# Sums of squares per head: head mask stationary in four column tiles instead of squares stationary

## The diff under test

Groups two to eight: the mask, padded to 32 columns (`head_w`), is stationary, and the squares move. Each of the four token tiles writes its own 32 rows of bank 0, heads on the partitions and tokens along the row; the two halves of the channels accumulate. VectorE copies the 128x128 block out of PSUM with the scaling by 1/16 and the epsilon (`sums_copy`), and TensorE transposes it (`sums_turn`) for `newton`, which then has one link less. Group one keeps the old form (`first_squares`). From the second pass of the loop on, both halves of the squares stand together, ahead of the first q projection; in the first pass they stay apart. VectorE makes `head_w` in the first pass.

```diff
--- before.py
+++ after.py
@@ -161,6 +161,8 @@
         identb = sb("identb", [P, P], BF16)
         ones = sb("ones", [P, P])
         hmask = sb("hmask", [P, HC])
+        head_w = sb("head_w", [P, DC, 32])
+        sq_sums = sb("sq_sums", [P, P])
         pmask = sb("pmask", [P, 2])
         dt_b = sb("dt_b", [P, NPAIR])
         kind_i = sb("kind_i", [P, NPAIR, 2], I32)
@@ -249,6 +251,8 @@
         Y_BANK = [[bank[4], bank[5]], [bank[6], bank[7]]]
         K_BANK, Q_BANK, V_BANK = bank[0:2], bank[2:4], bank[0:2]
         scratch = bank[0].rearrange("q (i k) -> q i k", k=PP * NH)
+        sq_rows, sq_cols = bank[0][:, 0:P], bank[0][:, P:2 * P]
+        head_ok, sq_mm, sq_cp = sem("head_ok"), sem("sq_mm"), sem("sq_cp")
 
 
         def o_bank(g, h):
@@ -990,16 +994,30 @@
                     pe.matmul(o[j][:, :], wT[:, s, 0, cols], xT_lo[:, 0, :], start=False, stop=False)
                     pe.matmul(o[j][:, :], wT[:, s, 1, cols], xT_lo[:, 1, :], start=False, stop=True).then_inc(signal, 1)
 
-            def squares(g, k, half=None):
-                if half != 1:
-                    pe.wait_ge(ksq_ok, DC * g + k + 1)
-                    if k == 0:
-                        pe.wait_ge(kT_ok, DC * g + 1)
-                for p in range(PP) if half is None else range(2 * half, 2 * half + 2):
+            def first_squares(k):
+                pe.wait_ge(ksq_ok, k + 1)
+                if k == 0:
+                    pe.wait_ge(kT_ok, 1)
+                for p in range(PP):
                     last = pe.matmul(scratch[:, 0, p * NH + k * HC:p * NH + k * HC + HC], ksq[:, k, p * P:p * P + P], hmask[:, :],
                                      start=True, stop=True)
-                if k == DC - 1 and half != 0:
+                if k == DC - 1:
                     last.then_inc(var_mm, 1)
+
+            def squares(g, k):
+                pe.wait_ge(ksq_ok, DC * g + k + 1)
+                if k == 0:
+                    pe.wait_ge(kT_ok, DC * g + 1)
+                    pe.wait_ge(head_ok, 1)
+                for p in range(PP):
+                    last = pe.matmul(sq_rows[32 * p:32 * p + 32, :], head_w[:, k, :], ksq[:, k, p * P:p * P + P],
+                                     start=(k == 0), stop=(k == DC - 1))
+                if k == DC - 1:
+                    last.then_inc(sq_mm, 1)
+
+            def sums_turn(g):
+                pe.wait_ge(sq_cp, g)
+                pe.transpose(sq_cols, sq_sums[:, :], ident[:, :]).then_inc(var_mm, 1)
 
             def project_v(g):
                 pe.wait_ge(kT_ok, DC * g + DC)
@@ -1037,8 +1055,8 @@
             pe.transpose(bank[4][0:2 * NPAIR, 0:P], cs[:, :, :].rearrange("p k n -> p (k n)"), ident[:, :]).then_inc(cs_tr, 1)
             pe.wait_ge(wl_ok, 1)
             project_x(0, Q_BANK, 0, 0, q_mm)
-            squares(0, 0)
-            squares(0, 1)
+            first_squares(0)
+            first_squares(1)
             project_x(0, Q_BANK, 0, 1, q_mm)
 
             for g in range(G):
@@ -1095,11 +1113,18 @@
                     else:
                         pe.wait_ge(w1o_ok, 1)
                     squares(g + 1, 0)
+                    if g:
+                        squares(g + 1, 1)
                     project_whole(Q_BANK, 0, 0, q_mm)
                     values_pair(1, 0)
                     values_pair(1, 1)
-                    squares(g + 1, 1)
+                    if g:
+                        sums_turn(g + 1)
+                    else:
+                        squares(1, 1)
                     project_whole(Q_BANK, 0, 1, q_mm)
+                    if g == 0:
+                        sums_turn(1)
                     for p in range(PP):
                         project(g, p)
                 else:
@@ -1419,8 +1444,18 @@
                 dve.tensor_copy(identb[:, :], ident[:, :]).then_inc(dve_c, 1)
                 count[0] += 1
 
-            N_LINKS = 2 + 3 * NEWTON
+            N_LINKS = 1 + 3 * NEWTON
             C_LINKS = 5
+
+            def head_weights():
+                link(dve.memset(head_w[:, :, :], 0.0))
+                for k in range(DC):
+                    ins = dve.tensor_copy(head_w[:, k, k * HC:k * HC + HC], hmask[:, :])
+                ins.then_inc(head_ok, 1)
+
+            def sums_copy(g):
+                dve.wait_ge(sq_mm, g)
+                dve.tensor_scalar(sq_sums[:, :], sq_rows, 1.0 / DK, LN_EPS, ALU.mult, ALU.add).then_inc(sq_cp, 1)
 
             def newton(g):
                 done = [0]
@@ -1428,12 +1463,21 @@
                 def step(ins):
                     done[0] += 1
                     ins.then_inc(attn_c, 1)
-                    dve.wait_ge(attn_c, N_LINKS * g + done[0])
+                    dve.wait_ge(attn_c, N_LINKS * g + done[0] + (1 if g else 0))
+
+                def by_block(m):
+                    return m.rearrange("q (n k) -> q n k", k=NH)
 
                 dve.wait_ge(var_mm, g + 1)
-                sums, ve, t, seed = (scratch[:, i, :] for i in range(4))
-                y = rs[:, :]
-                step(dve.tensor_scalar(ve, sums, 1.0 / DK, LN_EPS, ALU.mult, ALU.add))
+                t, seed = (by_block(scratch[:, 4 + i, :]) for i in range(2))
+                y = by_block(rs[:, :])
+                if g:
+                    ve = sq_cols.rearrange("q (n k) -> q n k", k=32)[:, :, 0:NH]
+                else:
+                    ve = by_block(scratch[:, 6, :])
+                    dve.tensor_scalar(ve, by_block(scratch[:, 0, :]), 1.0 / DK, LN_EPS, ALU.mult, ALU.add).then_inc(attn_c, 1)
+                    dve.wait_ge(attn_c, 1)
+                    done[0] = 1
                 step(dve.tensor_scalar(seed.bitcast(I32), ve.bitcast(I32), 1, None, ALU.logical_shift_right))
                 step(dve.tensor_scalar(y.bitcast(I32), seed.bitcast(I32), -1.0, RSQRT_SEED, ALU.mult, ALU.add))
                 for n in range(NEWTON):
@@ -1443,7 +1487,7 @@
                     if n < NEWTON - 1:
                         step(last)
                 last.then_inc(rs_ok, 1)
-                assert done[0] == N_LINKS
+                assert done[0] == N_LINKS + (0 if g else 1)
 
             def scale_v(g, p):
                 dve.wait_ge(rs_ok, g + 1)
@@ -1499,6 +1543,7 @@
                     pooling_setup()
                     dve.wait_ge(w1o_mm, 1)
                     dve.tensor_copy(w1o, bank[2][:, 0:DC * NA]).then_inc(w1o_ok, 1)
+                    head_weights()
                 if g:
                     softmax_scores(c)
                 if g >= 2 and g < G - 1:
@@ -1509,6 +1554,8 @@
                     softmax_weights(c)
                 if g < G - 1:
                     low_y(g, 0)
+                    if g:
+                        sums_copy(g + 1)
                 if g == 0:
                     gu_scales(1)
                 elif g == 1:
@@ -1519,6 +1566,8 @@
                     link(dve.tensor_scalar(clip_s[:, 1, :], clip_s[:, 0, :], 1.0, QMAX, ALU.add, ALU.mult))
                     link(dve.reciprocal(clip_s[:, 2, :], clip_s[:, 1, :]))
                 low_y(g, 1)
+                if g == 0:
+                    sums_copy(1)
                 if g + 1 < G:
                     newton(g + 1)
                 else:
```

## What the kernel has to compute

```python
qkv = (x @ W_qkv.T).reshape(B, L, 3, H, dk)      # H = 16 heads, dk = 16
q, k, v = (qkv[:, :, 0], qkv[:, :, 1], qkv[:, :, 2])
mu = jnp.mean(k, axis=-1, keepdims=True)         # layer norm of k, per head
var = jnp.var(k, axis=-1, keepdims=True)
k = (k - mu) * jax.lax.rsqrt(var + 1e-05)
...
S = gamma * S + v_t[..., :, None] * k_t[..., None, :]
y_t = jnp.einsum('bhde,bhe->bhd', S, q_t)
...
return y @ W_o.T
```

## The kernel as it stood

| | |
|---|---|
| median of three timed runs | 291.74 us |
| the profiled execution's own time | 290.9 us |
| its span | 289.1 us |
| TensorE matmuls (PE) busy | 276.1 us, 96% |
| VectorE (DVE) busy | 233.9 us, 81% |
| ScalarE (ACT) busy | 166.8 us, 58% |
| GpSimd (POOL) busy | 142.0 us, 49% |
| the squares matmuls, line 999 | 16.7 us busy in 128 records, mean 258 ns |
| granted TensorE clock | 9 in tenths or more in every slice |
| chain that ended last | PE 68%, DVE 14%, ACT 8% |

### One profiled run, no edit

The page is one execution under the profiler, slowest core; times in us unless marked ns, Lnnn a source line. Parts: engine busy times, 40 slices in busy tenths (PEclk is TensorE's granted clock), DMA queues, the critical chain, the costliest instruction groups (busy, mean ns, idle before and its releaser), DMA issues.

```text
span 289.1 us, 10662 instructions
## 1 busy us (share of the span) xinstructions
PE 276.1 (96%) x4684; PEld 204.8 (71%) x4691; DVE 233.9 (81%) x471; ACT 166.8 (58%) x275; POOL 142.0 (49%) x136
## 2 busy tenths in 40 slices
PE   5799999999999999999999999999999999998995
PEld 5788789689889879888978988987864334443331
DVE  6989987599698696875777866685888999999995
ACT  2881557456467553454245155323598999956991
POOL 6919594960890692385188033003002477860561
PEclk9999999999999999999999999999999999999999
DMA  6980405204401600710530220040002932000177
GB/s 190 308 245 3 147 2 207 92 2 130 167 3 38 257 5 2 259 38 2 187 109 5 60 91 2 5 144 8 2 1 80 366 136 73 2 1 0 39 258 287
DMA packets 19278, 28.58 MB, mean 99 GB/s; under 512 B 1888, under 2 KB 9632, under 8 KB 19232
## 3 DMA queue, kind: packets, MB, share of 16 engines
q1 hardware_dynamic: 19232, 27.90, 28.5%
HBM read 19.48 MB, written 8.42 MB: 97 GB/s over the span
## 4 chain that ended last, share of the span: by engine, by line
PE 68%; DVE 14%; ACT 8%; issue 4%; POOL 3%; DMA 1%; DVEq 0%; ACTq 0%
PE psum L803 17%; PE psum L844 7%; PE psum L828 5%; PE psum L999 5%; PE psum L866 5%; PE psum L1194 4%; PE psum L1213 3%; PE psum L984 3%; PE psum L908 3%; POOL arena L528 2%; ACT silu L766 2%; PE psum L990 2%; PE psum L991 2%; PE psum L985 2%; PE psum L986 2%
## 5 line engine op out<-in xcount | busy, mean ns | idle before, releaser
L1377 DVE TENSOR_TENSOR arena<-psum,xq_mem 128x512 f32<-128x512 f32 x64 | 39.7, 684 | 10.6 <-PE psum L828 10.3
L471 POOL TENSOR_TENSOR xT_lo<-arena,xT 128x512 fp32r<-128x512 f32 x14 | 17.6, 1274 | 51.7 <-ACT xT L610 51.7
L595 ACT ACTIVATE arena<-psum,pmask 128x512 f32<-128x512 f32 x32 | 20.3, 684 | 25.2 <-PE psum L991 23.9
L1194 PE MATMUL psum<-xq_mem,guT 128*128 128x512 bf16 x149 | 33.4, 379 | 0.5 <-POOL xq_mem L516 0.3
L1194 PEld LDWEIGHTS psum<-xq_mem,guT 128*128 128x128 bf16 x152 | 14.4, 98 | 19.1 <-DVE arena L1573 1.0
L844 PEld LDWEIGHTS psum<-arena 64*32 64x32 f32 x2048 | 21.7, 105 | 6.9 <-issue 6.7
L748 ACT ACTIVATE silu<-psum,gu_x 128x1024 f32<-128x1024 f32 (+1 forms) x24 | 25.0, 1045 | 2.5 <-PE psum L1194 1.4
L1577 DVE TENSOR_REDUCE h_max<-arena 128x1 f32<-128x1024 f32 (+1 forms) x24 | 25.9, 1122 | 0.2
L844 PE MATMUL psum<-arena 64*32 64x64 f32 x2048 | 25.6, 225 | 0.5 <-DVE arena L1377 0.4
L610 ACT ACTIVATE xT<-arena 128x512 fp32r<-128x512 f32 x14 | 8.1, 623 | 30.0 <-PE psum L803 24.3
L1394 DVE TENSOR_TENSOR yT_lo<-psum,yT 128x256 fp32r<-128x256 f32 x32 | 12.0, 416 | 11.1 <-ACT yT L604 10.9
(11 more groups left out here) (243 smaller groups left out, 747.7 us busy)
## 6 DMA issues: line engine op xcount, KB each, us to landing
arena<-in_x SPq DMA_DIRECT2D x9, 512.0 KB, 4.0
x_dram<-arena SPq DMA_DIRECT2D x8, 512.0 KB, 4.0
pooled<-x_dram SPq DMA_DIRECT2D x8, 512.0 KB, 5.0
out<-pooled SPq DMA_DIRECT2D x15, 256.0 KB, 2.6
xin<-in_x_t SPq DMA_DIRECT2D x7, 512.0 KB, 4.8
cs_rows<-cs_dram SPq DMA_DIRECT2D x12, 256.0 KB, 5.3
pooled<-in_w_qkv_t SPq DMA_DIRECT2D x3, 256.0 KB, 4.5
pooled<-in_w_down SPq DMA_DIRECT2D x1, 704.0 KB, 8.0
```

The source lines that it names most:

```text
L471: pool.tensor_tensor(xT_lo[:, k, :], xrotT[:, k, :], xT[:, k, :].bitcast(F32), ALU.subtract).then_inc(xl_ok, 1)
L595: act.activation(qblk[:, c, odd, :], Q_BANK[c][:, :], ACT.Identity, scale=pmask[:, odd:odd + 1]).then_inc(q_ok, 1)
L1194: mm = pe.matmul(o[:, 512 * half:512 * half + 512], gT[i][:, c, v * P:v * P + P], xq[:, c, TB * n + 512 * half:TB * n + 512 * half + 512], ...
L1377: dve.tensor_tensor(dec[:, c, r, :, :], bank[S_BANK[r]].rearrange("q (n k) -> q n k", n=PP), two_heads, ALU.mult).then_inc(dec_done, 1)
```

## Forecast, written ahead of the run

TensorE was taken to bound groups two to eight; 6.4 us saved, less 0.6 us for setup and 0.3 us for rotated-input waits, gave 5.5 us, so 291.7 - 5.5 = 286.2 us, between 284.8 and 288.6 us.

## Timing with the edit

Change in run time: -1.8%.

The changed kernel takes 286.11 us (median of four runs, 285.79 to 286.69) against 291.6 us of the kernel before (291.21 to 291.84): ratio 0.9821, 95% interval 0.9801 to 0.9841 (the two medians alone give 0.981). That is 5.5 us less. The profiled execution of the changed kernel is the slowest of its four, 286.69 us with a span of 285.0 us (the spans of the other three are 284.1 to 284.4 us), and that of the kernel before took 290.9 us, less than any of its four timed runs. So the two traces are only 4.1 us of span apart, and passes (turns of TensorE's loop, one per group) are compared one by one.

The account below looks back on a forecast made before the run.

Parts of the forecast that it names:

- Groups two to eight are TensorE's: Groups two to eight: TensorE bounds the kernel, so time taken off its row comes off the end unless new hand-overs stop it.
- without a gap: Groups two to eight: TensorE goes from one block of matmuls into the next with no idle time between.
- The new blocks take 0.70 us a group: Squares on TensorE: four matmuls in four column tiles most likely take 0.35 us, or 0.70 us a group.
- the transpose 0.21 us: TensorE, behind the new squares: turning the sums costs half of a pair that took 0.42 us, so 0.21 us.
- The saving per group: TensorE, each of seven groups: 1.82 - 0.70 - 0.21 = 0.91 us less, 6.4 us in all.
- The slow rival: Squares: column tiles do not run together, 2.0 us a group, kernel 295.0 us; slower by over 0.2% had chance 0.03.
- The setup of the head weights costs 0.6 us: First pass: VectorE clears and fills the head weights in three small operations, adding an estimated 0.6 us of TensorE wait.
- The copy of the sums is hidden: VectorE: the copy follows a 0.74 us subtraction, while the transpose is due about two microseconds later; no cost expected.
- Newton still ends ahead of the next values projection: Behind the squares: Newton loses one of ten links and finishes before the next values projection; no cost counted.
- Some 0.3 us go to the rotated input in the second pass: Second pass: TensorE may lose some 0.3 us to waits for the rotated input.

## Looking back

### Why the prediction was right in its time and wrong in four of its terms

**What made the kernel 5.5 us faster.** TensorE sets the time of groups two to eight. The sums of squares now cost it 0.57 us a group, plus a transpose of 0.08 us, where they had cost 1.82 us. The cause is that four matmuls in four column tiles run at the same time. When all of them were sent through one column tile and to its 32 rows of PSUM, with the same shapes and the same number of instructions but with the sums of the other rows and the accumulation of the two halves left out, a group's eight matmuls took 1.86 us and the kernel 293.8 us, slower than the kernel before (291.3 us on that chip). Whether the shared tile or the shared rows of PSUM held them apart there was not tried; either way, swapping the operands alone gains nothing; spreading the matmuls over the tiles is worth 7.7 us (293.8 to 286.11, the two timed on different occasions). When the old form was only moved to the new place in the order, the kernel took 291.20 to 291.88 us at full granted clock, so the order did not bring it. When two more blocks of squares were put into each group, still over four column tiles, the seventh turn of the loop grew by 0.43 us and the kernel took 289.85 us in place of 286.11 us.

The Trainium skill, "TensorEngine Tiling (Array Packing)", section "Theoretical Speedup", gives a tiling factor of 4 and a speedup of up to 4 times for a dimension of 32 or less. The traces agree: one by one a matmul takes 1.86 / 8 = 0.233 us, and in the kernel with two more blocks of squares each added block of four took 0.22 us, 0.055 us a matmul, about four times less.

**Groups two to eight are TensorE's: right.** A pass is one turn of TensorE's loop. The seventh, with no new wait in it, shrank by 1.14 us, and TensorE's own saving there is 1.17 us. Only "without a gap" was a little too much: the kernel before has waits of 0.25 and 0.36 us in the second pass.

**The new blocks take 0.70 us a group, the transpose 0.21 us: both too large.** They took 0.57 and 0.08 us. The transpose was priced at half of a pair that took 0.42 us between two blocks of other shapes; at its new place, right before a projection, it costs 0.08 us from start to start. The saving per group was 1.17 us and not 0.91, and six groups with the halves together make 7.0 us. In the first pass, where the halves stay apart and take 0.35 us each, TensorE's lag behind the kernel before shrank from 1.26 us at the squares to 0.34 us at the end of the pass, 0.92 us. That is 7.9 us in all and not 6.4. The slow rival, in which the tiles do not run together, was put at 295.0 us; the kernel with one column tile took 293.8 us, as a matmul then costs 0.233 us and not 0.25, and the transpose less too.

**The setup of the head weights costs 0.6 us: too small.** The squares of the first pass started at 36.23 in place of 34.97, 1.26 us later, of which 0.1 us had come from before. The 0.6 us was an estimate with no row behind it. Clearing took 0.112 us, but of the two copies of 8 columns one took 0.902 us, from 35.11, and the other 0.159 us, from 35.92. The row that was read as a wait of the matmuls, 0.47 us on VectorE, is idle time of the weight loads; the matmuls themselves started 0.44 us after the last one of the projection, against 0.32 us from a projection to the block behind it in the third pass, so they were held up by about 0.1 us. The view of the tile, changed kernel (duration ns min/median/max), and GpSimd's timeline at that time:

```profile
L1453 DVE COPY head_w<-hmask x2: 159/530/902, 35.1 to 35.9; 128x8 f32<-128x8 f32 x2
```

```profile
34.71 1.27 POOL L461 TENSOR_TENSOR arena<-xin,cs_rows 128x512 f32<-128x512 f32 x1 [2.47 <-DMA cs_rows<-cs_dram]
35.94 1.28 POOL L462 TENSOR_TENSOR arena<-xin,cs_rows 128x512 f32<-128x512 f32 x1
```

The long copy ended within 0.1 us of the end of GpSimd's first operation (34.71 + 1.27 = 35.98). With the weights made by GpSimd itself about 15 us after the start, the squares started at 35.17 and the kernel took 285.42 us. The Trainium skill, "SBUF — State Buffer", section "Who interferes with whom", states that a VectorE copy can enter a mode that needs the port pair it shares with GpSimd, when its operands meet the conditions, and that the engine which issues second is then blocked for the other's whole instruction. The trace agrees with it for this copy: GpSimd's operation had started at 34.71, the copy at 35.11. No run took GpSimd's operation away, so this cause is not shown.

**The copy of the sums is hidden: right.** It took 0.28 us and ended 0.64 us before its transpose in the third pass.

**Newton still ends ahead of the next values projection: right, but the projection waits for something else too.** Newton has ten links in place of eleven (not nine in place of ten) and ended at 67.30, before TensorE was ready for the projection at 67.61. But the projection also waits for the first half of the residual add that VectorE does behind Newton, and the prediction put that at nothing. TensorE, which arrives sooner now, waited 0.44 us for it in the third pass and 0.29 us in the fourth. Both follow passes in which VectorE also does the scales of weights, a reduction of 1.60 or 1.74 us. That is most of why these passes gained some 0.65 us and not 1.17; in the fourth, a block of 128 values matmuls also took 1.57 us in place of 1.41 us.

**Some 0.3 us go to the rotated input in the second pass: wrong in its cause.** That wait is 0.25 us before and after. The loss of that pass stood elsewhere: the subtraction of the softmax on VectorE took 1.11 us in place of 0.75 us, and the squares behind it waited 0.71 us in place of 0.36 us. Why the subtraction took longer was not tried.

**Not foreseen:** two gaps of 0.33 and 0.56 us inside blocks of values matmuls, with no releaser in the trace. With the first, in the fifth pass, a block of 128 matmuls took 1.94 us in place of 1.41 us. The second, in the last pass, is not new in kind: its block of 64 matmuls took 1.10 us in the kernel before, 1.08 us with the old form moved to the new place, and 1.20 to 1.40 us in the four kernels in which the squares move, against 0.79 us for such a block elsewhere. What TensorE waits for there was not tried.

**Why the time was hit all the same.** The saving of 7.9 us was 1.5 us larger than predicted, and what the setup, the softmax and the residual waits took back (1.26, 0.35, 0.44 and 0.29 us) was 1.4 us larger than the 0.9 us allowed. These terms alone leave 5.6 us, close to the 5.5 us between the medians. But the two traces differ by only 4.1 us: the fourth and fifth pass lost another 0.16 and 0.53 us in blocks of values matmuls, the part from the last pass on 0.44 us, and the rest went in pieces of 0.1 us or less a pass. The traced execution of the changed kernel is 0.6 us slower than its median, and that of the kernel before 0.7 us faster than its own. Which of these losses the other executions had, no trace shows. The 286.2 us rested on errors that cancel, which is luck; what was known is the place and kind of the saving.

### What to carry to other kernels

When many small matmuls hold a wide stationary operand and move only a few columns, put the narrow operand in the array and spread the matmuls over column tiles: without the spreading the swap was worth nothing here, with it the block took a third of its time. Read such a block from its start to the start of what follows, because the median duration of one record (273 ns) was the same whether the tiles ran together or not. When the bounding engine becomes faster, list for each of its later waits every condition, also those it has always found fulfilled, and keep one-time setup off an engine whose wait already shows.

### What the hardware showed beyond expectation

- A transpose of 128x128 fp32 cost 0.08 us from start to start between a block of values matmuls and a projection, against 0.42 us for two between other blocks.
- A VectorE copy of 8 columns took 0.902 us beside a running GpSimd operation, 0.159 us for its twin.
- With the old squares moved together, the clock fell in the second pass of the traced execution: TensorE waited 0.49 us until 57.80, worked on without a gap, and from 60.5 to 63.5 us the granted clock was 0.50, the lower level of 1.2 GHz, before it returned to full. That kernel took 292.47 to 292.79 us in the seven runs with a mean clock under 1.0, and 291.20 to 291.88 us in the three others. The changed kernel waits longer there (0.71 us) and kept the full clock in that pass. Why is open.
